# Expert numbers packed eight to a word, and a loop over slot tiles written out

**Profile.** One profiled execution on the slowest core, in us unless ns is written; L12 is line 12 of the kernel. 1 busy time (PEld: TensorE's weight loads), 2 busy tenths in 40 slices (PEclk: granted clock), 3 DMA queues, 4 the chain that ended last, 5 costly groups with the idle time before them and its releaser, 6 DMA issues.

```text
span 349.9 us, 8725 instructions
## 1 busy us (share of the span) xinstructions
PE 289.8 (83%) x2782; PEld 268.5 (77%) x2798; DVE 267.4 (76%) x567; ACT 191.0 (55%) x425; POOL 168.0 (48%) x179
## 2 busy tenths in 40 slices
PE   0479999999999999999959898999899799897000
PEld 0159888999999999999958797898799699896000
DVE  1889798899888788887771699499499499898075
ACT  0376576776666577777950665466366366562000
POOL 7133000017777777771000077477487577777300
PEclk9995589999999999999996999899899899999655
DMA  6999600001111111116960001001001001010298
GB/s 194 312 378 312 245 0 2 1 2 54 55 53 53 57 53 48 53 53 160 296 156 2 1 34 46 32 34 47 30 33 45 38 30 42 29 39 23 74 340 307
DMA packets 28892, 32.90 MB, mean 94 GB/s; under 512 B 5169, under 2 KB 20022, under 8 KB 28864
## 3 DMA queue, kind: packets, MB, share of 16 engines
q1 hardware_dynamic: 21552, 23.10, 20.8%
q0 software_dynamic: 4544, 8.47, 6.9%
q10 hardware_dynamic: 2768, 0.96, 1.2%
HBM read 16.64 MB, written 16.79 MB: 96 GB/s over the span
## 4 chain that ended last, share of the span: by engine, by line
PE 43%; POOL 19%; issue 12%; DMA 10%; DVE 9%; ACT 2%; ACTq 2%; POOLq 0%; DVEq 0%; SPq 0%
POOL slot_rows L342 18%; DMA SLOT_ROWS<-slot_rows 6%; PE bank L1054 5%; PE bank L1056 4%; PE bank L1070 4%; PE bank L1069 4%; PE bank L1055 4%; PE bank L1071 4%; PE bank L904 4%; PE bank L1041 3%; PE bank L889 2%; PE bank L942 2%; DMA SLOT_ROWS<-expert_results 2%; PE bank L880 2%; ACTq L362 1%
## 5 line engine op out<-in xcount | busy, mean ns | idle before, releaser
L350 POOL DMA_INDIRECT expert_results<-WRAW,SLOT_ROWS x78 | 90.7, 1163 | 77.8 <-DVE WRAW L830 65.3
L342 POOL DMA_INDIRECT slot_rows<-SLOT_ROWS,slot_i x64 | 63.1, 985 | 60.6 <-DVE slot_i L774 41.4
L491 ACT ACTIVATE KF<-bank,b1s 128x256 f32<-128x256 f32 x156 | 61.1, 474 | 41.9 <-PE bank L1056 40.4
L1069 PE MATMUL bank<-W2h,QF 128*128 x312 | 57.9, 226 | 1.6 <-DVE QF L797 1.6
L1070 PE MATMUL bank<-W2l,QF 128*128 x312 | 57.6, 225 | 0.0
L1071 PE MATMUL bank<-W2h,QF 128*128 x312 | 57.5, 225 | 0.0
L942 PEld LDWEIGHTS bank<-VA,KF 128*128 128x128 f32 x256 | 48.3, 198 | 5.7 <-issue 1.0
L797 DVE TENSOR_TENSOR QF<-KF,QF 128x1024 f16<-128x1024 f32 x39 | 47.8, 1225 | 1.4
L1054 PE MATMUL bank<-XTS,W1l 128*128 128x256 f16 x156 | 43.9, 281 | 0.4 <-issue 0.2
L1056 PE MATMUL bank<-XTS,W1h 128*128 128x256 f16 x156 | 44.2, 283 | 0.0
L1055 PE MATMUL bank<-XTS,W1h 128*128 128x256 f16 x156 | 43.9, 282 | 0.0
(11 more groups left out here) (194 smaller groups left out, 685.5 us busy)
## 6 DMA issues: line engine op xcount, KB each, us to landing
slot_rows<-PREFILL SPq DMA_DIRECT2D x20, 260.0 KB, 3.2
SLOT_ROWS<-slot_rows SPq DMA_DIRECT2D x1, 5070.0 KB, 20.9
WRAW<-in_L_ffn_W SPq DMA_DIRECT2D x2, 2048.0 KB, 12.8
SLOT_ROWS<-expert_results SPq DMA_DIRECT2D x16, 256.0 KB, 6.0
X<-in_L_attn_x SPq DMA_DIRECT2D x4, 512.0 KB, 8.2
out<-X SPq DMA_DIRECT2D x8, 256.0 KB, 5.4
expert_results<-WRAW,SLOT_ROWS POOLq DMA_INDIRECT x78
slot_rows<-SLOT_ROWS,slot_i POOLq DMA_INDIRECT x64, 2.3
```

Source lines behind the costliest of these rows:

```text
L342: nc.gpsimd.indirect_dma_start(rows_dram, bass.IndirectOffsetOnAxis(ap=slot_i[:, c:c + 1], axis=0), XS[:, c // NT, c % NT, :], None).then_ ...
L350: nc.gpsimd.indirect_dma_start(y_dram, bass.IndirectOffsetOnAxis(ap=ids[:, t, D:D + 1], axis=0), YT[:, t, :], None, bounds_check=NO_ROW - ...
L491: last = nc.scalar.activation(Hf[:, u, c * TS:(c + 1) * TS], up_bank(u, c), ACT.Relu, bias=b1s[:, ds(e, 1), c:c + 1].rearrange("p a c -> p ...
L1069: mm(to, hl, hi, start=(c == 0), stop=False)
```

**Starting point.**

| | before |
|---|---|
| time, median | 351.49 us |
| span of the profiled execution | 349.9 us |
| TensorE matmul, busy | 289.8 us (83%) |
| VectorE, busy | 267.4 us (76%) |
| ScalarE, busy | 191.0 us (55%) |
| GpSimd, busy | 168.0 us (48%) |
| "issue" on the chain that ended last | 12% of the span |

**Computes.**

```python
xn = _layernorm(x)
q, k, v = (xn @ W + b for W, b in ((Wq, bq), (Wk, bk), (Wv, bv)))     # 16 heads of 8
q_prime, k_prime = features(q), features(k)                           # elu(. @ random_matrix) + 1
att = (q_prime @ (k_prime.T @ v)) / max(q_prime @ k_prime.sum(), 1e-6)
att = att @ Wo + bo

logits = xn @ Wr + br                                                 # 8 experts
topk_logits, topk_idx = top_k(logits, 2)
gates = softmax(topk_logits)
h = relu(einsum('td,edh->teh', xn, W1) + b1)                          # 512 hidden
y = einsum('teh,eho->teo', h, W2) + b2
ffn = einsum('te,teo->to', dense_gates, y)
out = x + att + ffn
```

**Modification.** The expert numbers of eight tiles are multiplied by powers of eight and summed into one word, so five words hold the numbers of all tiles. TensorE, ScalarE and VectorE each load the five words once into registers and take out a tile's number by a shift and a mask. The loop over turns is written out, so that a tile's index is a constant in the program. VectorE makes the words in `tile_experts`, GpSimd the powers of eight among its constants. The helper `experts` becomes `load_experts` and `expert_of`.

```diff
--- before.py
+++ after.py
@@ -141,7 +141,8 @@
         slot_f, slot_i = sb("slot_f", [P, TOPK * NT]), sb("slot_i", [P, TOPK * NT], i32)
         ended = sb("ended", [P, ROOM, E])
         expert_f = sb("expert_f", [P, ROOM])
-        expert_i = sb("expert_i", [P, ROOM], i32)
+        place8 = sb("place8", [P, GROUP])
+        packed_f, packed_i = sb("packed_f", [P, TURNS]), sb("packed_i", [P, TURNS], i32)
         VA = sb("VA", [P, 2, NJ, NC, KVW])
         BD = sb("BD", [P, NC, KVW])
         den = sb("den", [P, NJ * NC, HC])
@@ -193,6 +194,7 @@
             "slot_rows_transposed", "slot_rows_copied", "up_done", "hidden_ready", "hidden_split",
             "down_done", "y_ready"))
         s_mread = sem("maxima_read")
+        s_packed = sem("experts_packed")
         s_ysc = sem("y_scattered")
         s_yb = [sem(f"y_back{i}") for i in range(OUT_CHUNKS)]
         s_fin, s_comb, s_norm, s_hi16 = sem("chunk_combined"), sem("tile_combined"), sem("norm_step"), sem("hidden_hi")
@@ -220,17 +222,19 @@
                 body(b, first % 2)
                 body(b + 1, (first + 1) % 2)
 
-        def experts(engine, first, n):
+        def load_experts(engine):
 
             return list(nc.values_load_multi_w_load_instructions(
-                expert_i[0:1, ds(first, n)], engines=[engine], min_val=0, max_val=E - 1,
-                skip_runtime_bounds_check_because="the program clamps them to E - 1")[1])
-
-        def slot_tile(v, g, k, i=0, n=SUB):
-
-            v = v.rearrange("p (g q) w -> p g q w", q=GROUP * SUB)[:, ds(g + k // GROUP, 1)]
-            at = k % GROUP * SUB + i
-            return v[:, :, at:at + n, :].rearrange("p a q w -> p (a q) w")
+                packed_i[0:1, 0:TURNS], engines=[engine], min_val=0, max_val=E ** GROUP - 1,
+                skip_runtime_bounds_check_because="eight ids of three bits")[1])
+
+        def expert_of(eng, packed, t):
+
+            return eng.snap((packed[t // GROUP] >> (t % GROUP * 3)) & (E - 1))
+
+        def slot_tile(v, t, i=0, n=SUB):
+
+            return v[:, t * SUB + i:t * SUB + i + n, :]
 
         def up_bank(u, c):
 
@@ -312,6 +316,8 @@
                            allow_small_or_imprecise_dtypes=True)
             link(nc.gpsimd.iota(tile_no[:], pattern=[[1, ROOM]], base=0, channel_multiplier=0,
                                 allow_small_or_imprecise_dtypes=True))
+            for k in range(GROUP):
+                nc.gpsimd.memset(place8[:, k:k + 1], float(E ** k))
             nc.gpsimd.iota(XS.bitcast(i32)[:, :, :, D], pattern=[[T, TOPK], [1, NT]], base=0,
                            channel_multiplier=NT).then_inc(s_const, 1)
 
@@ -483,8 +489,8 @@
                 wait(act, m_up, t - 1)
                 nc.scalar.copy(XTS[:, u, :], rows_bank(t, u)[:, 0:TS]).then_inc(m_xT, 1)
 
-            def relus(g, k, e):
-                t, u = GROUP * g + k, k % 2
+            def relus(t):
+                u, e = t % 2, expert_of(act, packed, t)
                 act.wait_ge(m_up, t + 1)
                 wait(act, m_split, t - 1)
                 for c in range(HCH):
@@ -509,21 +515,15 @@
             copy_rows(0, 0)
             step(16, 0)
             copy_rows(1, 1)
-            relus(0, 0, experts(mybir.EngineType.Activation, 0, 1)[0])
+            act.wait_ge(s_packed, 1)
+            packed = load_experts(mybir.EngineType.Activation)
+            relus(0)
             step(17, 1)
             copy_rows(2, 0)
-
-
-            def turn(g, n=GROUP, first=0):
-                e = experts(mybir.EngineType.Activation, GROUP * g, n)
-                for k in range(first, n):
-                    relus(g, k, e[k])
-                    if live(GROUP * g + k + 2, MOE_TILES):
-                        copy_rows(GROUP * g + k + 2, k % 2)
-            turn(0, first=1)
-            with act.Fori(1, TURNS - 1) as g:
-                turn(g)
-            turn(TURNS - 1, MOE_TILES - GROUP * (TURNS - 1))
+            for t in range(1, MOE_TILES):
+                relus(t)
+                if live(t + 2, MOE_TILES):
+                    copy_rows(t + 2, t % 2)
 
 
         @block.vector
@@ -786,10 +786,14 @@
                 link(V.tensor_tensor(ended[:], spread(tile_no[:].unsqueeze(2), 2, E),
                                      spread(tinc.unsqueeze(1), 1, ROOM), ALU.is_ge))
                 link(V.tensor_reduce(expert_f[:], ended[:], AX.X, ALU.add))
-                link(V.tensor_scalar(expert_i[:], expert_f[:], float(E - 1), None, ALU.min))
-
-            def split(g, k):
-                t, u = GROUP * g + k, k % 2
+                by_turn = expert_f[:].rearrange("p (g k) -> p g k", k=GROUP)
+                link(V.scalar_tensor_tensor(by_turn, by_turn, float(E - 1), spread(place8[:].unsqueeze(1), 1, TURNS),
+                                            ALU.min, ALU.mult))
+                link(V.tensor_reduce(packed_f[:], by_turn, AX.X, ALU.add))
+                V.tensor_copy(packed_i[:], packed_f[:]).then_inc(s_packed, 1)
+
+            def split(t):
+                u = t % 2
                 dve.wait_ge(m_h, t + 1)
                 wait(dve, m_down, t - 1)
                 V.tensor_copy(Hs[:, u, 0, :], Hf[:, u, :]).then_inc(s_hi16, 1)
@@ -819,28 +823,24 @@
             step(17, 1)
 
 
-            def result(g, k, e):
-
-                t, u = GROUP * g + k, k % 2
-                y = slot_tile(YT, g, k)
+            def result(t):
+
+                u, e = t % 2, expert_of(dve, packed, t)
+                y = slot_tile(YT, t)
                 dve.wait_ge(m_down, t + 1)
                 V.scalar_tensor_tensor(y, bank[6 + u][:, 0:SUB * D].rearrange("p (s d) -> p s d", s=SUB),
                                        c2[:], spread(b2_sb[:, ds(e, 1), :], 1, SUB), ALU.mult, ALU.add).then_inc(m_yraw, 1)
                 dve.wait_ge(m_yraw, t + 1)
-                V.tensor_tensor(y, y, spread(slot_tile(SLOT_ROWS, g, k)[:, :, D + 1:D + 2], 2, D), ALU.mult).then_inc(m_y, 1)
-
-            def turn(g, e):
-
-                for k in range(len(e)):
-                    result(g, k, e[k])
-                    if live(GROUP * g + k + 2, MOE_TILES):
-                        split(g, k + 2)
-            split(0, 0)
-            split(0, 1)
-            with dve.Fori(0, TURNS - 1) as g:
-                turn(g, experts(mybir.EngineType.DVE, GROUP * g, GROUP))
-            first = GROUP * (TURNS - 1)
-            turn(TURNS - 1, experts(mybir.EngineType.DVE, first, MOE_TILES - first))
+                V.tensor_tensor(y, y, spread(slot_tile(SLOT_ROWS, t)[:, :, D + 1:D + 2], 2, D), ALU.mult).then_inc(m_y, 1)
+
+            split(0)
+            split(1)
+            dve.wait_ge(s_packed, 1)
+            packed = load_experts(mybir.EngineType.DVE)
+            for t in range(MOE_TILES):
+                result(t)
+                if live(t + 2, MOE_TILES):
+                    split(t + 2)
 
 
             for g in range(OUT_CHUNKS):
@@ -1032,19 +1032,22 @@
 
             words = SLOT_ROWS[:].bitcast(f16)
 
-            def rows(g, k):
-                t, u = GROUP * g + k, k % 2
+            def rows(t):
+                u = t % 2
                 wait(pe, m_xT, t - 1)
                 for part in range(2):
                     for i in range(SUB):
                         at = (part * SUB + i) * P // 2
                         last = nc.tensor.transpose(
                             rows_bank(t, u)[:, at:at + P // 2].bitcast(f16),
-                            slot_tile(words, g, k, i, 1)[:, :, part * D:(part + 1) * D].rearrange("p a d -> p (a d)"), identh[:])
+                            slot_tile(words, t, i, 1)[:, :, part * D:(part + 1) * D].rearrange("p a d -> p (a d)"), identh[:])
                 last.then_inc(m_T, 1)
 
-            def up(g, k, e):
-                t, u = GROUP * g + k, k % 2
+            expert_at = {}
+
+            def up(t):
+                u = t % 2
+                e = expert_at[t] = expert_of(pe, packed, t)
                 pe.wait_ge(m_xT, t + 1)
                 wait(pe, m_h, t - 1)
                 xh = XTS[:, u, 0:TS // 2].bitcast(f16)
@@ -1056,8 +1059,8 @@
                     last = mm(to, hi, xh, start=False, stop=True)
                 last.then_inc(m_up, 1)
 
-            def down(g, k, e):
-                t, u = GROUP * g + k, k % 2
+            def down(t):
+                u, e = t % 2, expert_at[t]
                 pe.wait_ge(m_split, t + 1)
                 wait(pe, m_y, t - 1)
                 for i in range(SUB):
@@ -1079,31 +1082,21 @@
             pe.wait_ge(s_load, 16)
             pe.wait_ge(xhi_ready, NBATCH)
             pe.wait_ge(xlo_ready, NBATCH)
-            rows(0, 0)
-            e = experts(mybir.EngineType.PE, 0, GROUP + 1)
+            rows(0)
+            pe.wait_ge(s_packed, 1)
+            packed = load_experts(mybir.EngineType.PE)
             pe.wait_ge(s_wsplit, E)
-            step(16, 0, after_kv=lambda: up(0, 0, e[0]))
-            rows(0, 1)
-            step(17, 1, lambda: (rows(0, 2), up(0, 1, e[1])))
-
```

(25 more changed lines are left out.)

**Outcome.** Run time went down by 4.0%.

The changed kernel takes 337.53 us (median of four runs, 336.13 to 339.12) against 351.44 us for the kernel before (four runs, 351.28 to 353.93): a ratio of 0.9598, with a 95% interval of 0.9562 to 0.9634, or 13.9 us less. The profiled execution has a span of 334.4 us, against 349.9; it is the fastest of the four, so its difference of 15.5 us is a little larger than that of the medians.

A forecast was written before the change was run, and what follows sets the result against it. The prediction took TensorE to bound the kernel from about 200 to 318 us. Its sum was 351.5 - 14.3 (turn borders) - 0.4 (first load) = 336.8 us, range 334.5 to 340.5.

The forecast's parts named there:

- TensorE bounds the stretch: From about 200 to 318 us TensorE is never idle while its loop body runs, 2.87 us a tile; VectorE follows it.
- The breaks between turns come from the loads, and the clock's fall behind them: At four turn borders TensorE waits on loading eight to ten expert numbers; longer gaps halve its clock; 14.3 us lost in all.
- the 2.5 us that the prediction gave it: After the longer gaps at turn borders, TensorE's granted clock falls to half for some 2.5 us.
- the 7.3 us of standing: At four turn borders TensorE stands still for its own instruction stream, 7.3 us in all, because it loads expert numbers there.
- Shift and mask hide behind the matmuls: In each tile, two more register operations on TensorE should hide, as its sequencer ran ahead of 0.06 us matmuls.
- the way to a slower time that the prediction named: Register work opens 0.5 us ahead of each of 39 up products: 19.5 us return, about 356 us; slower given chance 0.02.
- No stall on straight code: Writing out the loop brings no code stall, since the first and last turn were already straight code at the same pace.
- 14.3 us for the borders: Losses at the four turn borders of 4.18, 4.55, 4.46 and 1.11 us, all on the path that sets the end.
- 0.4 us for the first load: TensorE's first load becomes shorter, worth perhaps 0.4 us.

**Why the prediction was right.**

The main cause of the gain: at every turn border TensorE stood still until a load of eight to ten expert numbers into its registers had ended, and behind the three longer of these gaps its clock fell to half (granted clock 0.50 for 3.4 us each time). Together that cost 14.3 us in the trace before: 7.3 us of standing, and 7.0 us more in the tiles behind the gaps. About 5.1 us of these 7.0 go to the lower clock, an estimate from half of the three stretches below; the rest lies mostly in the first matmuls behind a gap. The changed kernel has neither. With fourteen numbers loaded at each of three borders and nothing else undone it took 351.8 us, as much as the kernel before; with four numbers at a time it took 338.6 us. The three stretches at the lower clock, in the trace before:

```profile
core 0: us, PE busy (x) PEld busy (x) DVE busy (x) ACT busy (x) POOL busy (x), PEclk, DMA share, GB/s
220.50:223.92 3.42, 3.42 (x31) 3.17 (x29) 0.00 (x0) 1.57 (x4) 1.48 (x2) 0.50 0.10 38
247.81:251.22 3.41, 3.41 (x29) 3.04 (x27) 0.00 (x0) 1.57 (x4) 1.33 (x2) 0.50 0.10 38
275.12:278.53 3.41, 3.41 (x27) 2.95 (x26) 0.00 (x0) 1.54 (x4) 1.57 (x2) 0.50 0.11 41
```

Point by point:

- **TensorE bounds the stretch.** Right, but by little. In the changed kernel it is busy for 104.91 of 104.97 us of the slot tiles, at 2.87 us a tile, and VectorE starts on each tile's result at a nearly constant 0.30 us after TensorE's last matmul of it. But VectorE is busy for 99.77 us of the same stretch and no longer waits, and the chain that ended last runs along it there. A faster TensorE alone would probably gain little more; no run tested that.
- **The breaks between turns come from the loads, and the clock's fall behind them.** Right, and tested. With loads of the old length put back on TensorE alone the changed kernel took 344.2 us, and with such loads on all three engines 343.3 us, so the loads of ScalarE and VectorE cost nothing measurable. With gaps of 2.4 us, made by longer loads without any loop, the clock fell behind two of three. A fall lasted 3.4 us and not the 2.5 us that the prediction gave it; its sum did not use that figure. The Trainium skill ("TensorE: Matmul & The Clock Gate", section "HAM oscillation — how this bites in real kernels") tells of a kernel whose waits between bursts of matmuls throttle the array again and again; the trace before agrees, behind waits of 1.81 to 2.20 us, with a mean granted clock of 0.83 in the stretches around three borders.
- **What the loop itself had to do with it.** The prediction put the 7.3 us of standing down to the loads alone, and this step was too simple. With only the loop written out and every load kept, TensorE stands for 5.3 us: about 2 us of the gaps belonged to the loop. They weigh more than that, because behind gaps of 0.97 to 1.45 us the clock did not fall any more, and that kernel already takes 343.3 us. With only the packing done it takes 341.2 us. The two parts gained 7.2 and 9.3 us alone (from 350.4 us in those runs) and 13.9 us together; they overlap, as either of them saves the clock.
- **Shift and mask hide behind the matmuls.** Right for this kernel, but closer than the prediction thought. It argued that a sequencer which did address work for every 0.06 us matmul would take two more operations. There was less such work than that: TensorE has 21 register operations beside the 40 matmuls of a tile in the old loop, 16 where only the loop is written out, and 18 in the changed kernel. These run at 2.87 us a tile. In the loop with packed words it has about 23, and a tile takes 2.94 to 3.07 us. With 28 operations in the written-out kernel a tile takes 3.70 us, and the whole 369.1 us. That is the way to a slower time that the prediction named, a gap ahead of every up product (0.56 us in one tile that the chain shows). So writing the loop out, which spared five operations a tile, made room for the two of the extraction; that their number is what slows the packed loop is likely, but not shown.
- **No stall on straight code.** Right: with every tile written out TensorE was idle for 0.06 us in 105.
- **The sum.** 14.3 us for the borders and 0.4 us for the first load, 14.7 us together; the medians differ by 13.9 us. The start of the last scatters moved by 15.0 us in the two traces, but the profiled execution after, at 336.13 us, lies 1.4 us below the median of its kernel. TensorE's first load took 0.78 us instead of 1.05, so the term for it was nearer 0.3 than 0.4 us.

**What to carry to other kernels.**

A register load stops the busiest engine for about as long as it lasts beyond the work that is still queued when it begins, so load less at once: here four numbers every four tiles opened no gap and cost 0.15 us a load, and ten every eight tiles opened gaps of about 1.4 us even without a loop. Before numbers are packed to be taken apart again, count the register operations that the engine already does for each piece of work: here 18 to 21 beside 40 matmuls were hidden, and 28 cost 0.83 us a tile. A gap on TensorE must be priced with the clock: look at the granted clock behind it, not at the idle time alone.

**What the runs showed of the hardware that was not expected.**

- A register load on TensorE lasts by the number of values while matmuls run: 1.00 us for four, 1.99 for eight, 2.46 for ten, 3.50 for fourteen, some 0.25 us each. At the start of the tiles, ahead of the steady run of matmuls, nine took 1.05 us and five 0.78 us.
- In written-out code the load began about 1.1 us before TensorE ran dry, so a gap is the load's time less 1.1 us: 2.46 gives 1.37, 3.50 gives 2.4, and 1.00 gives none. Behind the two jumps back of the old loop it began only 0.6 us before, and 0.25 us more passed between its end and the next transposes.
- In the profiled executions the granted clock fell to 0.50 behind all three gaps of 1.81 to 2.20 us of the kernel before and behind two of three gaps of about 2.4 us in the run with fourteen numbers; it held behind every border gap of 0.90 to 1.45 us.
- Ten register operations more on TensorE cost 0.83 us a tile, 0.08 us each, or 0.12 us each if the first three were hidden; a matmul of 128 columns takes 0.06 us.
- A shift delayed VectorE's operation on a tile's result by some 0.08 us: with shift and mask it started 0.30 us after TensorE's last matmul, with the mask alone some 0.22 us.
